# A decoder layer's cross-attention: context in two pieces, key parts stored from ACT's queue, query splits on Pool

### Which function is being tuned?

```python
def rms_norm(x, g):
    return x * jax.lax.rsqrt(jnp.mean(x * x, axis=-1, keepdims=True) + EPS) * g

def attention(q, k, v, kv_mask=None):
    s = jnp.einsum('bqhd,bkhd->bhqk', q, k) * SCALE
    if kv_mask is not None:
        s = jnp.where(kv_mask[:, None, None, :], s, jnp.float32(-1000000000.0))
    p = jax.nn.softmax(s, axis=-1)
    return jnp.einsum('bhqk,bkhd->bqhd', p, v)
...
ctx_img = context[:, :IMG_TOKENS]        # 257 rows
ctx_txt = context[:, IMG_TOKENS:]        # 1344 rows
q = rms_norm(x @ w_q.T + b_q, g_q).reshape(b, -1, HEADS, HEAD_DIM)   # 16 heads of 16
k = rms_norm(ctx_txt @ w_k.T + b_k, g_k).reshape(b, -1, HEADS, HEAD_DIM)
v = (ctx_txt @ w_v.T + b_v).reshape(b, -1, HEADS, HEAD_DIM)
k_img = rms_norm(ctx_img @ w_k_img.T + b_k_img, g_k_img).reshape(b, -1, HEADS, HEAD_DIM)
v_img = (ctx_img @ w_v_img.T + b_v_img).reshape(b, -1, HEADS, HEAD_DIM)
out = (attention(q, k, v, kv_mask) + attention(q, k_img, v_img)).reshape(b, -1, DIM)
return out @ w_o.T + b_o
```

### What was edited?

- The context of a batch is loaded in two pieces, the first 7 tiles (896 rows) and the rest, each with a semaphore. In batch 0 the two pieces of batch 1's context are issued ahead of the keys of groups 2 and 3. In later batches the first piece is issued ahead of group 3's keys, as soon as the values of the first 7 tiles are projected.
- The three stores of each pair of key tiles become one, issued by ACT, at the third step after the pair was turned. In the start ACT also makes the middle key part.
- The fixed rows of kT are written in two pieces, group 0's first.
- The query splits of batches 1 to 3 move from VectorE to Pool, the second one from step 23 to 26.
- ACT's squares and Pool's norms of the keys come one step later. VectorE does the next batch's preparation ahead of the residual and the row norm of the batch before.
- In the start, Pool clears the constant columns of the values behind all lower key parts instead of between them.

```diff
@@ -1227,7 +1227,7 @@
     KEY_STEP = (4, 5, 6, 8, 10, 11, 14, 16, 19, 21, 23, 25, 28)
     FILL_STEP = (9, 13, 17, 22, 26, 30, 32)
     X_STEP, Q_STEP = 15, 18
-    SPLIT_STEP = (22, 23, 40, 41)
+    SPLIT_STEP = (22, 26, 40, 41)
     TURN_Q_STEP = (31, 33, 44, 46)
     WO_STEP, LN_STEP, X2_STEP = 7, 11, 14
     T_OUT, T_ATTN, T_WRITE, T_TURN = 3, 5, 10, 11
@@ -1345,7 +1345,8 @@
         consts_in, w_o_in = keep.consts_in, keep.w_o_in
         consts_set, pool_set, stack_set = sem("consts_set2"), sem("pool_set2"), sem("stack_set2")
         ctx_in, w_in = keep.ctx_in, keep.w_in
-        lens_in, rows_set, mask_step, rows_out, rows_in = [sem(n) for n in ("lens_in", "rows_set", "mask_step", "rows_out", "rows_in")]
+        lens_in, rows_set, mask_step, rows_out = [sem(n) for n in ("lens_in", "rows_set", "mask_step", "rows_out")]
+        rows_first_in, rows_in, mid_ready = [sem(n) for n in ("rows_first_in", "rows_in", "mid_ready")]
         mix_ready, valid_ready = [sem(n) for n in ("mix_ready", "valid_ready")]
         k_done, v_done, kb_ready, v_copied, ssq_done = [sem(n) for n in ("k_done", "v_done", "kb_ready", "v_copied", "ssq_done")]
         root_step, kn_ready = sem("root_step"), sem("kn_ready")
@@ -1389,6 +1390,27 @@
 
             return range(*(LEAD + (N_CH - LEAD) * min(u, SPAN) // SPAN for u in (t, t + 1)))
 
+        def heads_of(flat, n):
+            return flat.rearrange("p (h d) -> p h d", h=n)
+
+        def split_q(engine, unit, b, f):
+
+            half, q = f // 2, f % 2
+            engine.wait_ge(qn_ready, at(b, QT, QT))
+            if b and q == 0:
+                engine.wait_ge(mturn_done, at(b - 1, N_GROUPS, 2 * half + 2))
+            cols = slice(half * P, (half + 1) * P)
+            stack, whole, rest = q_stack[:, q, 8 * half:8 * half + 8], heads_of(qn[:, q, cols], 8), heads_of(q_rest[:, q, cols], 8)
+            for s in (0, 3, 5):
+                unit.tensor_copy(stack[:, :, s * XD:(s + 1) * XD], whole).then_inc(q_split, 1)
+            engine.wait_ge(q_split, at(b, 28, 7 * f + 3))
+            unit.tensor_tensor(rest, whole, stack[:, :, 0:XD], ALU.subtract).then_inc(q_split, 1)
+            engine.wait_ge(q_split, at(b, 28, 7 * f + 4))
+            for s in (1, 4):
+                unit.tensor_copy(stack[:, :, s * XD:(s + 1) * XD], rest).then_inc(q_split, 1)
+            engine.wait_ge(q_split, at(b, 28, 7 * f + 6))
+            unit.tensor_tensor(stack[:, :, 2 * XD:3 * XD], rest, stack[:, :, XD:2 * XD], ALU.subtract).then_inc(q_split, 1)
+
         def max_bank(b, g, i):
 
             return wide[:, ((b * N_GROUPS + g) * N_CH + i) % RING]
@@ -1454,20 +1476,24 @@
             sp.wait_ge(mask_step, 4)
             sp.dma_start(mask_rows, masks[:, :]).then_inc(rows_out, 16)
             sp.wait_ge(rows_out, 32)
-            sp.dma_start(kT[ROW_MAX:P, :, :], const_rows.unsqueeze(1).broadcast_to([N_ROWS, XH, L_ALL])).then_inc(rows_in, 16)
-
-            def store_keys(b, u):
-
-                n, lo = fill_cols(u), FILLS[u][0] * P
-                sp.wait_ge(part_step, at(b, 2 * N_F, 2 * u + 2))
-                for part in range(3):
-                    sp.dma_start(k_rows[b, part, :, lo:lo + n].rearrange("(d p) n -> p d n", p=P),
-                                 k_parts[:, (b * N_F + u) % 2, part, :, 0:n]).then_inc(k_stored[(b * N_F + u) % 2], 16)
+            sp.dma_start(kT[ROW_MAX:P, 0:GH, :], const_rows.unsqueeze(1).broadcast_to([N_ROWS, GH, L_ALL])).then_inc(rows_first_in, 16)
+            sp.dma_start(kT[ROW_MAX:P, GH:XH, :], const_rows.unsqueeze(1).broadcast_to([N_ROWS, XH - GH, L_ALL])).then_inc(rows_in, 16)
 
             def wait_stored(fills):
 
-                sp.wait_ge(k_stored[0], 48 * ((fills + 1) // 2))
-                sp.wait_ge(k_stored[1], 48 * (fills // 2))
+                sp.wait_ge(k_stored[0], 16 * ((fills + 1) // 2))
+                sp.wait_ge(k_stored[1], 16 * (fills // 2))
+
+            def next_ctx(b, piece):
+
+                if b + 1 == B:
+                    return
+                if piece == 0:
+                    sp.wait_ge(v_done, at(b, K_TILES, keep.CTX_TILES))
+                    keep.load_ctx(sp, dram, b + 1, 0, keep.CTX_SPLIT).then_inc(ctx_in, 16)
+                else:
+                    sp.wait_ge(v_done, at(b, K_TILES, K_TILES))
+                    keep.load_ctx(sp, dram, b + 1, keep.CTX_SPLIT, L_ALL).then_inc(keep.ctx_rest_in, 16)
 
             def load_keys(b, g, lo, hi, done):
 
@@ -1481,28 +1507,28 @@
                              mask_rows[b:b + 1, :].unsqueeze(1).broadcast_to([1, GH, L_ALL])).then_inc(done, 16)
 
             for b in range(B):
-                for u in range(3):
-                    store_keys(b, u)
                 if b == 0:
-                    sp.wait_ge(rows_in, 16)
+                    sp.wait_ge(rows_first_in, 16)
                 else:
                     sp.wait_ge(s_done, at(b - 1, N_S, 2 * K_TILES))
                 wait_stored(b * N_F + 3)
                 load_mask(b, 0, k_first_in)
                 load_keys(b, 0, 0, FIRST_COLS, k_first_in)
-                for u in range(3, N_F):
-                    store_keys(b, u)
                 wait_stored((b + 1) * N_F)
                 load_keys(b, 0, FIRST_COLS, L_ALL, k_in[0])
                 for g in range(1, N_GROUPS):
+                    if g == (3 if b else 2):
+                        next_ctx(b, 0)
+                    if not b and g == 3:
+                        next_ctx(b, 1)
                     if b:
                         sp.wait_ge(s_done, at(b - 1, N_S, 2 * K_TILES * (g + 1)))
+                    elif g == 1:
+                        sp.wait_ge(rows_in, 16)
                     load_mask(b, g, k_in[g])
                     load_keys(b, g, 0, L_ALL, k_in[g])
-                if b + 1 < B:
-                    sp.wait_ge(v_done, at(b, K_TILES, K_TILES))
-                    sp.dma_start(ctxT[:, :, :], dram["ctxT"][b + 1:b + 2].rearrange("a (k p) t -> p (a k) t", p=P))\
-                      .then_inc(ctx_in, 16)
+                if b:
+                    next_ctx(b, 1)
             b = B - 1
             sp.wait_ge(xb_ready, at(b, 1, 1))
             sp.wait_ge(v_done, at(b, K_TILES, K_TILES))
@@ -1532,6 +1558,8 @@
             def project_keys(b, t):
                 if t == 0:
                     pe.wait_ge(ctx_in, 16 * (b + 1))
+                if t == keep.CTX_TILES:
+                    pe.wait_ge(keep.ctx_rest_in, 16 * (b + 1))
                 if b:
                     work_read(pe, b, KEY_STEP[t])
                 elif t >= 2:
@@ -1658,6 +1686,8 @@
                     pe.wait_ge(v_copied, at(b, K_TILES, t + 1))
                 if g == 0 and t == MIX:
                     pe.wait_ge(vmix_ready, at(b, 1, 1))
+                if g == 0 and t == 0 and not b:
+                    pe.wait_ge(pool_set, 4)
                 pe.wait_ge(exp_done, at(b, N_S, slot + 2))
                 for side_, v_tile, rows in ([(0, t, n)] if t < MIX else [(0, t, 1), (1, K_TILES, n)] if t == MIX
                                             else [(1, t, n)]):
@@ -1871,9 +1901,6 @@
                 nc.vector.scalar_tensor_tensor(out=kn[0:n, t % 4, :], in0=yk[0:n, t % 4, :], scalar=rstd_v[0:n, t:t + 1],
                                                in1=g_k[kind(t)][0:n, :], op0=ALU.mult, op1=ALU.mult).then_inc(kn_ready, 1)
 
-            def heads_of(flat, n):
-                return flat.rearrange("p (h d) -> p h d", h=n)
-
             def split_rest(b, u):
 
                 n, ring = fill_cols(u), (b * N_F + u) % 2
@@ -1885,6 +1912,8 @@
 
             def bias_q(b):
                 dve.wait_ge(qp_done, at(b, 1, 1))
+                if b:
+                    dve.wait_ge(q_split, at(b, 28, 0))
                 nc.vector.tensor_tensor(yq[:, :, :], x_bank(b)[:, :].rearrange("p (q d) -> p q d", q=QT),
                                         b_q.unsqueeze(1).broadcast_to([P, QT, D]), ALU.add).then_inc(yq_ready, 1)
 
@@ -1900,24 +1929,6 @@
                 for q in range(QT):
                     nc.vector.scalar_tensor_tensor(out=qn[:, q, :], in0=yq[:, q, :], scalar=rstd_q[:, q:q + 1],
                                                    in1=g_q, op0=ALU.mult, op1=ALU.mult).then_inc(qn_ready, 1)
-
-            def split_q(b, f):
-
-                half, q = f // 2, f % 2
-                dve.wait_ge(qn_ready, at(b, QT, QT))
-                if b and q == 0:
-                    dve.wait_ge(mturn_done, at(b - 1, N_GROUPS, 2 * half + 2))
-                cols = slice(half * P, (half + 1) * P)
-                stack, whole, rest = q_stack[:, q, 8 * half:8 * half + 8], heads_of(qn[:, q, cols], 8), heads_of(q_rest[:, q, cols], 8)
-                for s in (0, 3, 5):
-                    nc.vector.tensor_copy(stack[:, :, s * XD:(s + 1) * XD], whole).then_inc(q_split, 1)
-                dve.wait_ge(q_split, at(b, 28, 7 * f + 3))
-                nc.vector.tensor_tensor(rest, whole, stack[:, :, 0:XD], ALU.subtract).then_inc(q_split, 1)
```

(81 more changed lines are left out.)

### What does the profiler show before the change?

The page is one execution under the profiler, slowest core; times in us unless marked ns, Lnnn a source line. Parts: engine busy times, 40 slices in busy tenths (PEclk is TensorE's granted clock), DMA queues, the critical chain, the costliest instruction groups (busy, mean ns, idle before and its releaser), DMA issues.

```text
span 1274.4 us, 20658 instructions
## 1 busy us (share of the span) xinstructions
PE 1150.3 (90%) x7220; PEld 718.9 (56%) x7220; DVE 861.4 (68%) x1703; ACT 569.1 (45%) x1465; POOL 502.1 (39%) x618
## 2 busy tenths in 40 slices
PE   5999999989978468899898989899999999999997
PEld 2555555555557225445454545445444788888885
DVE  4866867767728355775667656775785767777776
ACT  1641732723714124565455545566566333333331
POOL 4754655655527305530455006620000334334433
PEclk9999999999999668999999989999999999999999
DMA  8000000000103590146312740255102433333311
GB/s 340 10 9 1 9 9 1 18 1 1 48 2 81 103 150 21 45 82 80 70 41 54 103 91 14 57 87 77 44 2 69 122 116 109 109 103 113 116 60 44
DMA packets 57155, 83.22 MB, mean 65 GB/s; under 512 B 10232, under 2 KB 35770, under 8 KB 56932
## 3 DMA queue, kind: packets, MB, share of 16 engines
q1 hardware_dynamic: 54580, 72.23, 25.7%
q10 hardware_dynamic: 2480, 9.77, 2.0%
HBM read 70.70 MB, written 11.27 MB: 64 GB/s over the span
## 4 chain that ended last, share of the span: by engine, by line
PE 49%; DVE 8%; DMA 5%; ACT 3%; issue 3%; SPq 2%; POOL 1%; POOLq 0%; DVEq 0%; ACTq 0%
PE wide L846 7%; PE outs L1667 7%; PE wide L1529 7%; PE xscore L1647 5%; PE wide L1613 5%; DMA ctxT<-in_ctxT 4%; PE wide L872 4%; PE outs L846 3%; PE xturn L846 3%; PE xscore L872 3%; DVE mx_part L1926 3%; ACT probs L2277 2%; SPq L1475 1%; DMA key_parts<-k_parts 1%; DVE k_rest L1883 1%
## 5 line engine op out<-in xcount | busy, mean ns | idle before, releaser
L2277 ACT ACTIVATE probs<-xscore 128x512 f32<-128x512 f32 (+1 forms) x416 | 224.6, 593 | 71.5 <-PE xscore L1647 70.8
L1926 DVE TENSOR_REDUCE mx_part<-wide 128x1 f32<-128x448 f32 x384 | 214.5, 616 | 51.4 <-PE wide L1613 51.2
L1113 POOL TENSOR_TENSOR act_w<-prod,mix_w 128x512 f32<-128x512 f32 x66 | 107.1, 1624 | 183.7 <-DVE prod L1017 183.7
L1647 PE MATMUL xscore<-qTx,kTx 128*128 128x256 bf16 (+1 forms) x832 | 137.4, 282 | 16.6 <-ACT probs L2277 13.3
L1613 PE MATMUL wide<-kTx,qT 128*128 128x448 bf16 (+1 forms) x512 | 129.9, 352 | 20.2 <-issue 8.6
L1667 PE MATMUL outs<-probs,v 128*32 128x256 f32 (+2 forms) x1792 | 144.8, 398 | 0.1
L1529 PE MATMUL wide<-w_kv,ctxT 128*128 128x256 f32 (+1 forms) x360 | 103.2, 413 | 32.4 <-DMA ctxT<-in_ctxT 18.5
L598 ACT ACTIVATE probs<-score,negm 128x128 f32<-128x128 f32 (+1 forms) x256 | 104.3, 419 | 60.7 <-DVE negm L391 52.4
L542 POOL TENSOR_TENSOR probs<-probs,rden 128x256 f32<-128x256 f32 (+1 forms) x128 | 103.8, 842 | 59.3 <-DVE rden L407 59.3
L513 POOL TENSOR_TENSOR y_sin<-hT,sin 128x256 f32<-128x256 f32 x80 | 93.0, 1183 | 76.7 <-DVE hT L434 75.9
L1647 PEld LDWEIGHTS xscore<-qTx,kTx 128*128 128x128 bf16 (+1 forms) x832 | 73.3, 101 | 79.7 <-ACT probs L2277 54.1
(11 more groups left out here) (206 smaller groups left out, 2069.9 us busy)
## 6 DMA issues: line engine op xcount, KB each, us to landing
mix_w<-mix_rows SPq DMA_DIRECT2D x66, 256.0 KB, 3.3
kTx<-key_parts SPq DMA_DIRECT2D x72, 200.1 KB
weights<-in_pairs SPq DMA_DIRECT2D x33, 384.0 KB, 3.1
key_parts<-k_parts SPq DMA_DIRECT2D x72, 128.0 KB, 3.0
ctxT<-in_ctxT SPq DMA_DIRECT2D x3, 1601.0 KB, 13.7
shared<-in_qkv_wT ACTq DMA_DIRECT2D x3, 1024.0 KB, 9.6
kTx<-key_parts SPq DMA_DIRECT2D x24, 104.1 KB, 3.6
kTx<-key_parts SPq DMA_DIRECT2D x24, 96.0 KB
```

The costliest lines, as they stand in the source:

```text
L1113: self.nc.gpsimd.tensor_tensor(self.act_w[:, par, :], self.prod[:, par, :], self.mix[c][:, slot, :], ALU.mult)\
L1647: mm = nc.tensor.matmul(score[pair][0:n, e * T:(e + 1) * T], kT[:, g * GH + j, t * P:t * P + n], qT[:, g % 2, j, :], start=True, stop=True)
L1926: nc.vector.tensor_reduce(mx_part[:, q, e, c - 1:c] if c else mx[:, q, e, 0:1], max_bank(b, g, i)[:, 0:cols], AX_X, ALU.max).then_inc(mx_r ...
L2277: nc.scalar.activation(probs[0:n, m % 6, :, :].rearrange("p e t -> p (e t)"), score[pair][0:n, :], ACT.Exp).then_inc(exp_done, 1)
```

### How fast was the old version?

| | |
|---|---|
| median of 3 runs | 1273.61 us (1270.14 to 1276.09) |
| the profiled execution: time, span | 1276.2 us, 1274.4 us |
| PE busy | 1150.3 us (90%) |
| PEld busy | 718.9 us (56%) |
| DVE busy | 861.4 us (68%) |
| ACT busy | 569.1 us (45%) |
| POOL busy | 502.1 us (39%) |
| idle of PE ahead of key and value projections (L1529) | 32.4 us, of it 18.5 us released by the load of ctxT |
| mean granted TensorE clock | 0.962 |

### Faster or slower?

The kernel now needs 3.9% less time.

| | before | after |
|---|---|---|
| median | 1274.07 us | 1225.11 us (1223.42 to 1226.42) |
| ratio, 95% interval | | 0.9612, 0.9583 to 0.9641 |
| span of the profiled execution | 1274.4 us | 1222.2 us |
| PE busy (same 7220 matmuls) | 1150.3 us | 1133.4 us |
| mean granted clock | 0.962 | 0.982 |

The profiled execution of the kernel before took 1276.2 us, the longest of its four, so the two spans lie 52.2 us apart and not 49.

What follows compares the result with a forecast made beforehand. The prediction took TensorE to bound the cross-attention stage, with losses at the seams. It summed 18.5 (context waits) + 5 (clock) + 4 (start) + 3 (splits, squares) - 1 (ACT's stores) = 29.5 us, giving 1244 us, range 1231 to 1260.

Steps and rivals of the forecast that it cites:

- 18.5 us of waits: Cross-attention: TensorE idle in three waits for the next batch's context, longest 11.6 us; nearly all 18.5 us expected to go.
- the term for what VectorE and ACT hold up: Query splits leave VectorE and squares stop delaying exponentials: 3 us counted of the exponentials' 12.9 us of TensorE waits.
- The clock term: With less idle time, 5 us expected back from granted clock after the first context wait and the two shorter ones.
- the mean clock of 0.76 from 462 to 490 us: Reading behind the clock's 5 us: after the first context wait the granted clock averaged 0.76 over 28 us.
- undisturbed: Cross-attention stretch of the kernel before, taken as free of disturbance: TensorE busy 93.61 of 100 us at clock 0.97.
- The start: TensorE waits 7.4 us for keys back from memory; ACT's single stores and later value clears shorten that by 4 us.
- The price of 1 us for ACT's stores: Cost counted against the gain: 28 stores now issued by ACT, each waiting there for Pool, 1 us.
- The strongest objection: ACT blocks on Pool's late key parts, delaying exponentials about 1.5 us at 21 fills: 1279 us; chance of slower 0.04.

### Why the direction was right and the gain larger than forecast

The kernel went from 1274.07 to 1225.11 us, a ratio of 0.9612 (0.9583 to 0.9641). The forecast was 1244 us, 1231 to 1260. Most of the figures below are from the cross-attention stage of the traces, between VectorE's first and last copy of the turned queries (qTx; one copy for each quarter): 503.5 us before, 461.1 us after, so 42.4 us of the gain.

**The main cause is the context, and it was foreseen.** With the next batch's context loaded whole and behind all key loads again, the kernel took 1251.98 us: 26.9 of the 49 us are back, and 19.3 us of waits of TensorE for ctxT with them, in three places. The forecast counted 18.5 us of waits (the kernel before shows that figure in its list of waits) and 5 us of clock, 23.5 us. That is near the 26.9, and near the 22.0 us by which the three quarters with these waits became shorter. What it did not see is that two things act: moved to the old place but left in two pieces, the context costs 12.8 us, nearly all in the first quarter of batch 0, where it stood behind the key loads of two groups. In the later batches the place counts less than the size of the first piece: 896 KB arrive in time or 2.1 us late, 1601 KB 3.3 us late and more.

**The step that failed is the term for what VectorE and ACT hold up (the query splits leave VectorE, the squares no longer stand before the exponentials): 3 us forecast, about 18 measured.** The three quarters without a wait for the context in which these operations stand became 20.0 us shorter. With the query splits alone back on VectorE the kernel took 1231.64 us, 6.8 us more between the first and last query copies of the traces. With the squares, the key norms and VectorE's order as before it took 1236.76 us, 11.1 us more there (4.1 of them in quarters where the kernel before lost nothing, so its share of the gain is less sure). ACT's squares waited 91.1 us in 36 waits for VectorE's bias addition in this stage of the kernel before, 2.4 us in 4 waits in the kernel after, and 62.2 us in 36 waits with the squares and VectorE's order put back. The profile of the kernel before held two hints:

- The list of waits of the kernel before had a row "PE wide L1529 <- DVE k_rest L1883: 8.1, 6, 2.4", three waits of 2.4 us and three short ones, the very place where the splits stand on VectorE ahead of k_rest. It is 2.4 us in the kernel after and 6.9 us with the splits put back. The forecast named the splits and gave them no row.
- VectorE's busy share of 68% shows no trouble. But seven operations of 2 us in all, in front of the one operation that TensorE waits for, cost their whole length: with the splits put back they took 1.5 us, and the wait grew by 1.5 us. The average share says nothing on it. The forecast does not say why the splits got no price, so that this share misled it is only likely. Of the four split steps, those in the value quarter (40 and 41) cost nothing: that quarter took 34.6 us before, after and in every run.

**The clock term stopped at the context: 5 us forecast.** Between the first and the last query copy TensorE's busy time fell by 14.8 us for the same 3706 matmuls, from 457.65 to 442.83 us, while its idle time fell by 27.5 us. So for each idle microsecond that went, another half came back as clock. The forecast had tied the clock to the waits for the context. There its 5 us fit, since busy time fell by 5.4 us in the three quarters with these waits; but 9.3 us more went in the three with the waits for splits and exponentials, for which it had counted no clock. Its reading was not sound, though: the mean clock of 0.76 from 462 to 490 us does not lie behind the first wait, as it said, because that wait itself lasted from 467.9 to 479.5 us. In fact, between the copies, each wait of TensorE of 2.4 us or more in the kernel before had a stretch at 1.2 GHz behind it, those of the splits and of the exponentials too, and so had one of 1.31 us. The runs with one of these parts undone show the same link: busy time came back with the idle time, 7.8 us with 18.9 (context), 2.3 with 4.5 (splits), 4.9 with 6.2 (squares and order). The forecast also called the stretch from 490 to 590 us of the kernel before undisturbed; it holds two such low stretches, at 504 and at 534 us. These windows of the kernel before lie at a wait for the exponentials and at a wait for k_rest, with the clock in the third column from the end:

```profile
640.00:648.00 8.00, 5.41 (x37) 2.76 (x37) 2.99 (x8) 3.74 (x9) 6.04 (x9) 0.79 0.18 51
672.00:680.00 8.00, 5.61 (x44) 2.95 (x36) 6.26 (x25) 2.52 (x7) 3.07 (x7) 0.79 0.04 4
```

In the kernel after, one window holds all the rest of the three preparing batches and the last quarters, with no wait of TensorE above 0.7 us in it and the clock at its full level of 2.4 GHz:

```profile
462.00:908.00 446.00, 428.14 (x3593) 232.48 (x3591) 316.47 (x705) 268.75 (x567) 174.88 (x342) 1.00 0.36 63
```

The Trainium skill, "TensorE: Matmul & The Clock Gate", Part 1: The HAM clock gate, says that "the default state is throttled, and activity releases the throttle"; the 2.08 us that four matmuls took right behind a wait of 2.39 us, against 1.13 us in the kernel after, agree with it.

**The start was under-sized: 4 us forecast, 8.6 measured** (75.6 to 67.0 us from the first key projection to the first query copy). The forecast looked at one wait of 7.4 us for keys; in front of the same matmuls stood another of 8.6 us, and a wait of 5.6 us for the turned queries (qT). The first two fell from 16.1 to 11.0 us together and the third from 5.6 to 2.1. With the stores put back on SyncE's queue as three transfers the start took 70.4 us, where runs with the start as after took 67.0 to 68.8, and the first two waits were 15.8 us again. So the store path is 1.6 to 3.4 us of it. The remaining 5.2 us or more lie with the values' clears, the middle part on ACT and the fixed rows; they were not tried one by one, and the order on Pool is only argued from the timeline.

**The price of 1 us for ACT's stores is not shown.** With the stores taken from ACT, the stretch behind the start was 0.9 us shorter, of 461 us, and all of it in two quarters that were as much shorter in runs which left the stores on ACT. The strongest objection, that ACT would block on Pool's late key parts at every fill, came true in three places only and cost nothing that shows: from 462 to 908 us of the kernel after, ACT's exponentials stood behind Pool's key parts for 5.5 us in three waits of 1.8, and no wait of TensorE for the exponentials was over 0.7 us.

### What carries over to other kernels?

Where an engine's program is in order, list what stands ahead of each operation that the bounding engine waits for, and price that, whatever the busy share of the engine: 1.5 us of splits ahead of one subtraction cost 1.8 to 3.0 us each time. Take the waits of the bounding engine row by row, the ones of 2 to 3 us too, and add to each what the clock takes behind it; here it was 14.8 us on 27.5 in all. When a load is late, cut it so that the part needed first is small, before or besides moving it.

### What did the runs show of the hardware?

- Short waits of TensorE cost clock, but not all do. Between the query copies, all seven waits of 2.4 to 2.7 us in the kernel before and in the runs with a part undone had a stretch at 1.2 GHz behind them. Of five waits of 1.3 us two had one (for one of them the granted clock was 0.57 from 504 to 508 us of the kernel before), of three waits of 1.9 us two, and a wait of 2.1 us had none.
- One small operation of VectorE took longer where Pool worked beside it. The split's subtraction of 128x128 took 0.78 us in the kernel before at 672.68 us, while Pool was multiplying 128x256 operands, and 0.77 us at the same place in the two other batches; at 677.81 us it took 0.29 us. The Trainium skill, "Trainium Architecture — The Big Picture", "What this means for kernel authors", says that VectorE and GpSimd contend for a shared port pair by an exclusive lock; these durations agree with it, and no run here separates it from other causes.
- Pool was slower at the split than VectorE, but not by much: its four groups of operations took 0.77, 0.43, 0.53 and 0.47 us in the kernel after (2.2 us), against 0.61, 0.78, 0.36 and 0.29 us (2.0 us) on VectorE before, and 1.5 us on VectorE in the run with the splits put back.
